# Powers of a recurrence moved from VectorE to GpSimd, and Toeplitz products moved ahead of the group statistics

## The edit

- The chain that makes the powers is issued by GpSimd in place of VectorE, same operations and same order, except that VectorE computes the reciprocal of |A|^2.
- VectorE takes the statistics of the first 12 of 16 slices of x, waits for the end of the chain on GpSimd, makes the taps, and then takes the last 4 slices. The loads of x are issued in another order, with two semaphores.
- TensorE's products that turn the rows stand ahead of both products of the statistics and of the column sums. ScalarE's copies of them, and a scaling of the GLU weights (128 x 4096) that it takes over from VectorE, stand ahead of its square root.

```diff
@@ gpsimd
+                link = Chain(pool, s.s4)
+                pool.wait_ge(s.s4_in, 96)
+                pool.wait_ge(s.exps, 2)
...
+                for _ in range(DBL):
+                    link(pool.tensor_scalar(br, er, 2.0, None, ALU.add))
+                    cmul(y1, y2, er, ei, br, ei, x1, x2)
+                    link(pool.tensor_copy(er, y1))
+                    link(pool.tensor_copy(ei, y2))
...
+                m = 1
+                while m < Q:
...
+                    cmul(flat(t.vr, m, m), flat(t.vi, m, m), flat(t.vr, 0, m), flat(t.vi, 0, m), wide(10), wide(11),
+                         flat(t.v1, 0, m), flat(t.v2, 0, m))
+                    if 2 * m < Q:
+                        cmul(y1, y2, wr, wi, wr, wi, x1, x2)
...
+                powers.append(link.n)
@@ scalar
-                act.wait_ge(s.masks, 7)
-                act.wait_ge(s.gn_var, 1)
-                act.activation(t.dev[:, :], bank[1][:, 0:HB], ACT.Sqrt, bias=w.lneps[:, :]).then_inc(s.gn_sqrt, 1)
                 for n in range(4 * CH):
                     act.wait_ge(s.flip_ps, n + 1)
...
+                act.wait_ge(s.wts_in, 16 * 9)
+                act.activation(w.glu_hi[:, :, :].rearrange("p c n -> p (c n)"), t.wglu[:, :, :].rearrange("p c n -> p (c n)"), ACT.Copy, scale=WSC).then_inc(s.exps, 1)
+                act.wait_ge(s.masks, 7)
+                act.wait_ge(s.cs, 1)
+                act.activation(t.dev[:, :], bank[1][:, 0:HB], ACT.Sqrt, bias=w.lneps[:, :]).then_inc(s.gn_sqrt, 1)
@@ tensor
                 pe.wait_ge(s.masks, 7)
...
                 for c in range(CH):
                     pe.wait_ge(toep_in[c], 16 * 4)
...
+                pe.wait_ge(s.gn_mean, 1)
+                pe.matmul(bank[0][:, 0:HB], t.pairavg[:, :], t.gms[:, 0, :], start=True, stop=True).then_inc(s.gn_mean, 1)
+                pe.wait_ge(s.gn_mean, 3)
+                pe.matmul(bank[1][:, 0:HB], t.pairavg[:, :], t.gms[:, 1, :], start=True, stop=True).then_inc(s.cs, 1)
@@ vector
...
+                link(dve.reciprocal(t.inv[:, :, :], t.inv[:, :, :]))
                 for k in range(HB):
-                    if k % 4 == 0:
-                        dve.wait_ge(s.x_in, 16 * 8)
+                    dve.wait_ge(x_in[k // 8], 16 * 4)
+                    if k == HB - 4:
+                        dve.wait_ge(s.s4, powers[0])
+                        for c in range(CH):
+                            link(dve.tensor_reduce(t.kp[:, c, Q:2 * Q], t.vr[:, :, c, :], AX.X, ALU.add))
...
-                link(dve.tensor_scalar(w.glu_hi[:, :, :], t.wglu[:, :, :], WSC, None, ALU.mult))
+                dve.wait_ge(s.exps, 3)
```

More of the change, by code:

```diff
@@ L119, in prepare @@
             cim=([P, CH, N2], F32), dskip=([P, CH], F32), dt=([P, CH], F32),
-            c16=([P, 12, CH, N2], F32), vr=([P, Q, CH, N2], F32), vi=([P, Q, CH, N2], F32),
+            inv=([P, CH, N2], F32), sq=([P, CH, N2], F32), c16=([P, 12, CH, N2], F32), vr=([P, Q, CH, N2], F32), vi=([P, Q, CH, N2], F32),
             v1=([P, Q, CH, N2], F32), v2=([P, Q, CH, N2], F32), kp=([P, CH, KPW], F32),
@@ L124, in prepare @@
             csum=([P, C], F32), flip=([P, P], F32), rows=([P, 2, Q, 2 * Q], F32)))
-        s = sems(nc, ctx, "prep", "x_in s4_in wts_in masks exps gn_mean gn_var gn_sqrt dve kp_ready kp_out toep_in0 toep_in1 toep_in2 toep_in3 flip_ps flip_sb cs fold")
+        s = sems(nc, ctx, "prep", "x_in0 x_in1 s4 s4_in wts_in masks exps gn_mean gn_sqrt dve kp_ready kp_out toep_in0 toep_in1 toep_in2 toep_in3 flip_ps flip_sb cs")
+        x_in, powers = [s.x_in0, s.x_in1], []
         toep_in = [s.toep_in0, s.toep_in1, s.toep_in2, s.toep_in3]
@@ L135, in _ @@
                     sp.dma_start(dst[:, :, :], src.rearrange("(c p) n -> p c n", p=P)).then_inc(s.s4_in, 16)
-                for h in range(2):
-                    for k in range(0, HB, 4):
+                for k in range(0, HB, 4):
+                    for h in range(2):
                         sp.dma_start(t.xall[C * h:C * h + C, k:k + 4, :],
-                                     i.x[HB * h + k:HB * h + k + 4].rearrange("b c h w -> c b (h w)")).then_inc(s.x_in, 16)
+                                     i.x[HB * h + k:HB * h + k + 4].rearrange("b c h w -> c b (h w)")).then_inc(x_in[k // 8], 16)
                 sp.wait_ge(s.kp_ready, 1)
@@ L177, in _, with sl, tt, cmul @@
                                    pattern=[[-Q, 4], [1, Q]], channel_multiplier=1).then_inc(s.masks, 1)
+                link = Chain(pool, s.s4)
+                def sl(k):
+                    return t.c16[:, k, :, :]
+                def tt(out, a, b, op):
+                    link(pool.tensor_tensor(out, a, b, op))
+                def cmul(o_r, o_i, a_r, a_i, b_r, b_i, x1, x2):
+                    tt(x1, a_i, b_i, ALU.mult)
+                    tt(x2, a_r, b_i, ALU.mult)
+                    tt(o_i, a_i, b_r, ALU.mult)
+                    tt(o_i, o_i, x2, ALU.add)
+                    tt(x2, a_r, b_r, ALU.mult)
+                    tt(o_r, x2, x1, ALU.subtract)
@@ new lines, in _ @@
+                pool.wait_ge(s.s4_in, 96)
+                pool.wait_ge(s.exps, 2)
+                link(pool.tensor_scalar(t.are[:, :, :], t.are[:, :, :], -1.0, None, ALU.mult))
+                dtb = t.dt[:, :].unsqueeze(2).to_broadcast([P, CH, N2])
+                zr, zi, er, ei, x1, x2, y1, y2, br, bi, wr, wi = [sl(k) for k in range(12)]
+                DBL = 10
+                for o, a in ((zr, t.are), (zi, t.aim)):
+                    tt(o, a[:, :, :], dtb, ALU.mult)
+                    link(pool.tensor_scalar(o, o, 2.0 ** -DBL, None, ALU.mult))
@@ new lines, in _ @@
+                link(pool.tensor_scalar(er, zr, 1.0 / 6, 1.0, ALU.mult, ALU.add))
+                link(pool.tensor_scalar(ei, zi, 1.0 / 6, None, ALU.mult))
+                for k in (5, 4, 3, 2):
+                    cmul(y1, y2, er, ei, zr, zi, x1, x2)
+                    link(pool.tensor_scalar(er, y1, 1.0 / k, 1.0, ALU.mult, ALU.add))
+                    link(pool.tensor_scalar(ei, y2, 1.0 / k, None, ALU.mult))
+                cmul(y1, y2, er, ei, zr, zi, x1, x2)
+                link(pool.tensor_copy(er, y1))
@@ new lines, in _ @@
+                link(pool.tensor_copy(ei, y2))
+                for _ in range(DBL):
+                    link(pool.tensor_scalar(br, er, 2.0, None, ALU.add))
+                    cmul(y1, y2, er, ei, br, ei, x1, x2)
+                    link(pool.tensor_copy(er, y1))
+                    link(pool.tensor_copy(ei, y2))
+                link(pool.tensor_scalar(bi, t.aim[:, :, :], -1.0, None, ALU.mult))
+                cmul(y1, y2, er, ei, t.are[:, :, :], bi, x1, x2)
+                pool.wait_ge(s.dve, 5)
@@ new lines, in _ @@
+                tt(y1, y1, t.inv[:, :, :], ALU.mult)
+                tt(y2, y2, t.inv[:, :, :], ALU.mult)
+                cmul(t.vr[:, 0, :, :], t.vi[:, 0, :, :], t.cre[:, :, :], t.cim[:, :, :], y1, y2, x1, x2)
+                link(pool.tensor_scalar(wr, er, 1.0, None, ALU.add))
+                link(pool.tensor_copy(wi, ei))
+                m = 1
+                while m < Q:
+                    flat = lambda a, lo, n: a[:, lo:lo + n, :, :].rearrange("p t c n -> p t (c n)")
+                    wide = lambda k: t.c16[:, k, :, :].rearrange("p c n -> p (c n)").unsqueeze(1).to_broadcast([P, m, CH * N2])
+                    cmul(flat(t.vr, m, m), flat(t.vi, m, m), flat(t.vr, 0, m), flat(t.vi, 0, m), wide(10), wide(11),
+                         flat(t.v1, 0, m), flat(t.v2, 0, m))
+                    if 2 * m < Q:
+                        cmul(y1, y2, wr, wi, wr, wi, x1, x2)
+                        link(pool.tensor_copy(wr, y1))
+                        link(pool.tensor_copy(wi, y2))
+                    m *= 2
@@ L196, in _ @@
                 pe.wait_ge(s.masks, 7)
[L197 to L208, removed]
                 for c in range(CH):
@@ L222, in _ @@
                         mm.then_inc(s.flip_ps, 1)
+                pe.wait_ge(s.gn_mean, 1)
+                pe.matmul(bank[0][:, 0:HB], t.pairavg[:, :], t.gms[:, 0, :], start=True, stop=True).then_inc(s.gn_mean, 1)
+                pe.wait_ge(s.gn_mean, 3)
+                pe.matmul(bank[1][:, 0:HB], t.pairavg[:, :], t.gms[:, 1, :], start=True, stop=True).then_inc(s.cs, 1)
+                pe.wait_ge(s.kp_ready, 2)
+                for c in range(CH):
+                    mm = pe.matmul(bank[2][:, 0:C], t.onesq[:, :], w.wc[:, c, 0:C], start=(c == 0), stop=(c == CH - 1))
+                mm.then_inc(s.cs, 1)
+                for c in range(CH):
+                    mm = pe.matmul(bank[3][:, 0:1], t.wdec2[:, c, :], t.bet[:, c:c + 1], start=(c == 0), stop=(c == CH - 1))
+                mm.then_inc(s.cs, 1)
             @block.vector
@@ L226, in _ @@
                 link = Chain(dve, s.dve)
[L228 to L241, removed]
@@ L243, in _ @@
                 link(dve.memset(t.kp[:, :, :], 0.0))
                 dve.wait_ge(s.s4_in, 96)
[L245 to L297, removed]
```

(20 more changed lines are left out.)

## The program it belongs to

```python
v: mean and variance over each pair of channels and all pixels      # _gn, G=32 groups of 64 channels
dt = jnp.exp(log_dt)
A = -jnp.exp(A_log_real) + 1j * A_imag                # [512, 4]
dtA = A * dt[:, None]
Bd = (jnp.exp(dtA) - 1.0) / A
vand = jnp.exp(dtA[:, :, None] * jnp.arange(32))
K = 2.0 * jnp.einsum('dn,dnl->dl', Cc * Bd, vand).real
```

## Baseline

| quantity | value |
| --- | --- |
| time, median of 3 runs | 4364.31 us (4363.96 to 4368.05) |
| profiled execution, its own time | 4371.12 us |
| span of that execution | 4369.6 us |
| PE busy | 3607.3 us (83%) |
| DVE busy | 2433.1 us (56%) |
| ACT busy | 1850.9 us (42%) |
| POOL busy | 657.9 us (15%) |
| busy in the first 120 us: DVE | 75.68 us |
| busy in the first 120 us: POOL | 8.89 us |

### Profiler output for the unedited kernel

The page is one execution under the profiler, slowest core; times in us unless marked ns, Lnnn a source line. Parts: engine busy times, 40 slices in busy tenths (PEclk is TensorE's granted clock), DMA queues, the critical chain, the costliest instruction groups (busy, mean ns, idle before and its releaser), DMA issues. The chain is left out here.

```text
span 4369.6 us, 105195 instructions
## 1 busy us (share of the span) xinstructions
PE 3607.3 (83%) x42910; PEld 1883.5 (43%) x42910; DVE 2433.1 (56%) x3169; ACT 1850.9 (42%) x3379; POOL 657.9 (15%) x845
## 2 busy tenths in 40 slices
PE   0489999999999999999996558999899987555554
PEld 0144444444444444444442236777655553233332
DVE  6356666566665665666652676555788875221221
ACT  0334445444454444454442324554455544233332
POOL 0101111111111111111100213122344430000000
PEclk9689999999999999999998769999999999555555
DMA  6422323233233332333310510000000000000000
GB/s 121 100 75 75 76 71 93 68 77 81 70 88 84 76 80 71 73 89 74 73 51 10 121 34 3 3 3 3 11 19 14 19 15 0 1 19 0 19 19 19
DMA packets 95256, 218.43 MB, mean 50 GB/s; under 512 B 38843, under 2 KB 47171, under 8 KB 94883
## 3 DMA queue, kind: packets, MB, share of 16 engines
q1 hardware_dynamic: 65379, 124.35, 12.2%
q0 software_dynamic: 29504, 88.48, 8.2%
HBM read 49.06 MB, written 25.37 MB: 17 GB/s over the span
## 5 line engine op out<-in xcount | busy, mean ns | idle before, releaser
L450 PE MATMUL ps<-conv_hi,cw_glu_hi 128*128 128x512 f16 x2048 | 779.7, 381 | 4.7 <-DVE conv_lo L681 4.7
L451 PE MATMUL ps<-conv_lo,cw_glu_hi 128*128 128x512 f16 x2048 | 777.5, 380 | 0.0
L452 PE MATMUL ps<-conv_hi,cw_glu_lo 128*128 128x512 f16 x2048 | 777.4, 380 | 0.0
L1870 PE MATMUL ps<-rn_yx,fw_vw 128*32 128x32 f32 x4096 | 331.4, 252 | 298.5 <-ACT rn_yx L1882 296.3
L691 DVE SCALAR_TENSOR_TENSOR conv_th<-ps,cw_bglu,conv_th 128x512 f32<-128x512 f32 x256 | 192.2, 751 | 432.1 <-PE ps L452 430.9
L379 POOL DMA_DIRECT2D conv_zb<-conv_zt x384 | 194.2, 512 | 1494.9 <-PE ps L435 876.4
L1870 PEld LDWEIGHTS ps<-rn_yx,fw_vw 128*32 128x32 f32 x4096 | 193.5, 141 | 436.5 <-ACT rn_yx L1882 434.1
L1882 ACT ACTIVATE rn_yx<-ps 64x32 f32<-64x32 f32 x1024 | 195.6, 191 | 432.7 <-PE ps L1870 432.7
L450 PEld LDWEIGHTS ps<-conv_hi,cw_glu_hi 128*128 128x128 f16 x2048 | 200.2, 98 | 344.3 <-DVE conv_sv L695 62.9
L435 PE MATMUL ps<-conv_zb,cw_toep 64*32 64x64 f32 x8192 | 286.4, 219 | 73.3 <-DMA conv_za<-conv_zt 64.3
L435 PEld LDWEIGHTS ps<-conv_zb,cw_toep 64*32 64x32 f32 x8192 | 245.8, 107 | 183.7 <-issue 183.7
(11 more groups left out here) (345 smaller groups left out, 6378.2 us busy)
## 6 DMA issues: line engine op xcount, KB each, us to landing
conv_za<-conv_zt SPq DMA_DIRECT2D x128, 264.0 KB, 4.4
conv_zb<-conv_zt POOLq DMA_DIRECT2D x128, 264.0 KB, 4.8
conv_za<-conv_zt SPq DMA_DIRECT2D x256, 131.9 KB, 5.4
conv_zb<-conv_zt POOLq DMA_DIRECT2D x256, 131.9 KB, 5.5
prep_xall<-in_x_dram SPq DMA_DIRECT2D x8, 1024.0 KB, 30.1
conv_xin<-in_x_dram SPq DMA_DIRECT2D x32, 256.0 KB, 3.5
conv_xo<-in_x_dram POOLq DMA_DIRECT2D x64, 128.0 KB, 2.7
conv_tokens<-conv_xo POOLq DMA_DIRECT2D x64, 128.0 KB, 2.4
```

What stands on the lines that cost most here:

```text
L450: pe.matmul(o, w.glu_hi[:, k, col], t.hi[:, par, k, tok], start=(k == 0), stop=False)
L451: pe.matmul(o, w.glu_hi[:, k, col], t.lo[:, par, k, tok], start=False, stop=False)
L452: mm = pe.matmul(o, w.glu_lo[:, k, col], t.hi[:, par, k, tok], start=False, stop=(k == CH - 1))
L1870: mm = pe.matmul(ps[k:k + Q, n % 8, 0:B], f.vw[:, k:k + Q], t.yx[:, n, :], start=True, stop=True)
```

## Timing with the edit

New time over old: 1.0035, so close to no change.

The changed kernel took 4380.89 us (median of 6 runs, 4376.23 to 4385.03), the kernel before 4364.19 us beside it (6 runs, 4359.47 to 4368.05). The ratio is 1.0035 with a 95% interval of 1.0024 to 1.0045, a loss of about 15 us with an interval of 10.5 to 19.6 us (ratio less one, times 4364 us). The profiled executions, from which the rows come, were timed at 4380.97 us for the changed kernel and 4371.12 us for the kernel before.

What follows compares the result with a forecast made beforehand. The preparation's serial chain was taken to set the time: taps at about 80 us plus 55 us behind them, stage end about 135.5 us in place of 131.9, +4 us, thus 4368 us, range 4358 to 4386 us.

Steps and rivals of the forecast that it cites:

- the gain: In the preparation: row products no longer wait behind the statistics, as about 20 us of VectorE's statistics run beside the powers.
- GpSimd's slower chain: Powers in the preparation: 216 operations on GpSimd take some 62 us, so the taps leave at about 80 us, 13 us later.
- the tail behind the rows: Statistics' products, square root, weight splits and column sums now follow the turned rows: 18.1 us plus 1 us, used as 19.5 us.
- the path behind the taps: From the taps leaving to the end of the preparation: transfers, last products and statistics' tail, 55 us together.
- The way of the taps to HBM: First step after the taps leave, in the preparation: 2 us to HBM.
- the transfers of the rows: After the taps reach HBM: four tiles of rows at 6.7 us each, 27 us, with 1 us of start.
- the last products: TensorE's last products, after the transfers of the rows and before the statistics' tail: 5.5 us.
- the scaling of the GLU weights on ScalarE: In the preparation: moving the weight scaling to ScalarE was taken as neutral.
- GpSimd's pace: GpSimd's operations in the powers: 1.7 ns an element, fixed 0.18 us, and 0.06 us for each semaphore step.
- a straight line: Estimate for GpSimd from 617 ns at 256 elements and 1050 ns at 512: 1.7 ns an element plus fixed 0.18 us.
- the likeliest outcome: Whole kernel: stage end +4 us, 4368 us, no measurable difference (within 0.2%), chance 0.50.
- The way to the other side: GpSimd's powers at 0.05 us more for each dependent operation: taps at 91 us, kernel 4379 us; slower had chance 0.38.

Runs made afterwards that it cites:

- the second set of runs: The three follow-up kernels timed beside the kernel before on one chip, where the kernel before took 4369.85 us (median of 23 runs).

## Afterwards

### Why the kernel became slower, and what the prediction had right and wrong

**The main cause.** The preparation is a serial chain that ends the stage, and the change made its first link longer. The powers of the recurrence are 216 dependent operations; on GpSimd they took 69.6 us, and the taps that follow them left 20.8 us later (87.79 us in place of 66.97 us). With the powers put back on VectorE and everything else of the change kept, the taps left at 66.10 us, the convolution's first transfer came at 120.25 us in place of 142.66 us (0.8 us of it because the chain began sooner, at 15.61 us and not at 16.39 us), and the time was 0.9976 of the kernel before (0.9966 to 0.9987), in place of 1.0035. The pace of GpSimd's dependent small operations is thus the cause of the loss in the order that the change gives to the other engines.

**What turned the delay into time.** In the old order most of it was hidden. With the powers on GpSimd but the old order on TensorE and ScalarE, the stage ended only 5.9 us late for taps that were 20.6 us late (ratio 1.0021, 1.0011 to 1.0031), because the turned rows waited for the statistics and the column sums anyway. The new order starts at the taps: what comes behind them took nearly the same time in both runs that have it (54.9 us with GpSimd, 54.2 us with VectorE), so 21.7 us at the taps were 22.4 us at the end. The two halves of the change are worth +5.9 and -11.6 us alone, and +10.8 us together, not their sum of -5.7 us.

**Right that the gain is spent, wrong about where it comes from.** The prediction let about 20 us of VectorE's statistics run beside the powers, took that for the gain, and said that it is spent on GpSimd's slower chain and on the tail behind the rows. Both costs were there. But 12 of the 16 slices ran beside the powers, 14.4 us of work (9.59 plus 4.85), and that overlap is not what gained: the last four slices still wait for the taps, and TensorE left the statistics standing from 94 to 123 us. With the powers on VectorE and all 16 slices run after the taps, so without any of this overlap, the kernel was at its fastest, 0.9976. The gain came with the new order on TensorE, whose row products no longer wait for the statistics at all.

**Right in the sum: the path behind the taps.** It was put at 55 us, and the trace has 54.9 us. Part of that is luck. The way of the taps to HBM was put at 2 us and took 2.8 us (87.79 to 90.62), the transfers of the rows at 28 us with their start and took 28.8 us (90.62 to the last tile's products at 119.44), and the last products at 5.5 us, which took 3.64 us; the three misses nearly cancel. The tail was 19.6 us, from the end of the rows (119.44 plus 3.64 us) to the first transfer (142.66 us). The prediction added 1 us to 18.1 us and then used 19.5 us, and its 80 and 55 us make 135 us where it wrote 135.5 us; both slips are small. Within the tail, taking the scaling of the GLU weights on ScalarE as neutral held only by balance. VectorE lost 2.3 us of work from the tail, and ScalarE put 3.61 us ahead of the square root, which ended 5.8 us after the mean's product began (128.57 plus 0.27, less 123.02). In the kernel before that took 3.5 us, from 87.69 us to the end of this row:

```profile
90.94 0.27 ACT L187 ACTIVATE prep_dev<-ps,cw_lneps 128x16 f32<-128x16 f32 x1
```

No run moves the scaling alone.

**Wrong in size, and the step that failed: GpSimd's pace.** From two groups of 256 and 512 elements, 617 and 1050 ns, the prediction drew a straight line, added 0.06 us for each semaphore step, which no row of the kernel before shows, and came to 62 us for the chain and taps at 80 us. It was 69.6 us and 87.8 us. In this view of GpSimd alone are the length of the chain, its busy time with its 216 operations, then the granted clock of TensorE, the DMA share and GB/s:

```profile
16.39:85.94 69.55, 52.91 (x216) 1.00 0.54 111
```

Of the 7.6 us that are missing, 3.9 us lie in the busy time (52.9 us where the line gives 49.0 us) and 3.7 us between the operations (16.6 us, or 0.077 us a step, for 13.0 us). By shape, 5.9 us lie in the 192 operations of 16 elements: 0.298 us each (69.6 us less the wide ones, by 192) where the line and the step give 0.267 us. The other 1.7 us lie in the 24 wider ones, 12.4 us for 10.7. The line was drawn from shapes at least sixteen times as large as most of those that it had to price, and an error of 0.03 us counts some 200 times. Nor did it price its own shape here: 256 elements took 724 ns in the chain, where the group that it was drawn from had 617 ns; why is not shown. The slope measured in the chain is 2.1 ns for an element (724 less 222 ns, by 240), where the line had 1.7. The Trainium skill's GPSIMD Engine Reference, section 3.1 (Elementwise, side-by-side cycle accounting), has about 2.6 cycles for each element of a two-input operation; at the 1.2 GHz that it uses there this is an estimate of 2.2 ns, and the trace's 2.1 ns agree with it. The same section has GpSimd 1.96 times as slow as VectorE at 2048 elements, which no run here shows; from start to start it was 1.43 times at 16 elements here (0.300 to 0.210 us), so a chain of small dependent steps loses less than that figure says, but all of it lands on the path.

**Wrong: the likeliest outcome.** A stage end 4 us later, 4368 us and no measurable difference, was forecast; it ended 10.8 us later, and the kernel took 4380.89 us, 1.0035 of the time before. That is within the stated range, 4358 to 4386 us, near its upper end, and slower had a chance of 0.38. That the mistake in GpSimd's pace is what put the stage's end past the forecast is seen by putting the measured taps into the same sum: 87.8 plus 55 us is 142.8 us, and the trace has 142.66 us. The way to the other side that the prediction named, taps at 91 us and 4379 us for 0.05 us more an operation, is what came about in kind, with 0.035 us more an operation (7.6 us by 216) and taps at 87.8 us. That its time comes so near to 4380.89 us is in part luck: a stage end 10.8 us later makes 4375 us, and the other 5.9 us are in no step of that sum.

**Overlooked: the new order's tail could be cut.** The prediction took the 19.5 us behind the rows as given with the change, and within the change as it stands they are. They came from where two small products stood in TensorE's program. With these ahead of the rows (and ScalarE's square root and scaling ahead of its copies), GpSimd's powers unchanged, the first transfer came at 126.17 us and the ratio was 0.9988 (0.9979 to 0.9998). No run has both the powers on VectorE and this shorter tail.

**Open.** The medians of the two kernels differ by 16.7 us where the stage's end moved by 10.8 us. The interval, 10.5 to 19.6 us, holds 10.8 us only at its edge. The two profiled executions differ by 9.9 us in span and by hardly anything behind the stage, but they are not alike: the one of the kernel before took 4371.12 us, 6.9 us above the median of its six runs and above the longest of them, the one of the changed kernel took 4380.97 us, its median. So the traces can't show whether the other 5.9 us lie behind the preparation. In the second set of runs the kernel before took 4369.85 us, 5.7 us more than in the first, as much as is missing here; whether these microseconds belong to the change stays open.

### What to carry to other kernels

An engine that is free is not yet a good home for a chain of small dependent operations: price it from start to start at the very shape of the chain, and multiply by its length, before the overlap is counted as a gain. When two halves of a change touch the same serial path, time them apart: here one was a gain and the other a loss, and each was read from where the path's links stood (taps, end of the rows, first transfer) better than from the total. And an engine's program order is a dependency: products that were ready at 94 us waited until 123 us, for nothing but their place in the queue.

### What the runs showed of the hardware that was not expected

The column sums and the decoder's bias, eight products that the profile has as 16 instructions, took 1.97 plus 1.81 us behind VectorE's tail in the changed kernel and 1.10 plus 1.00 us right behind the rows, with the statistics' products ahead of the rows. The windows have the span, the busy us and instructions of PE, PEld, DVE, ACT and POOL, then the granted clock, the share of the DMA engines and GB/s. In the changed kernel:

```profile
137.00:141.20 4.20, 3.57 (x16) 3.49 (x16) 0.51 (x3) 0.00 (x0) 0.00 (x0) 0.50 0.00 0
```

and with the statistics' products ahead of the rows:

```profile
122.70:124.70 2.00, 1.98 (x20) 1.86 (x16) 0.00 (x0) 0.60 (x1) 0.00 (x0) 1.00 0.00 0
```

The second stretch also holds the last four of the rows' products. The granted clock was 0.50 (1.2 GHz) in the first, after TensorE had idled for 13 us, and 1.00 (2.4 GHz) in the second, right behind 3.64 us of products without a gap. The same products were 1.7 us shorter there (3.78 less 2.10, the sums of the two rows). The clock's record doesn't account for all of it, though. In the kernel before they took the same 1.97 and 1.81 us after 12.7 us of idle time, and the granted clock of that stretch reads 1.00:

```profile
102.30 1.97 PE L204 MATMUL ps<-cw_wc,prep_onesq 128*128 128x64 f32 x8 [12.74 <-DVE prep_wdec L341]
...
104.06 1.81 PE L207 MATMUL ps<-prep_bet,prep_wdec 128*128 128x1 f32 x8
```

```profile
102.00:106.00 4.00, 3.70 (x20) 3.69 (x24) 0.34 (x2) 0.00 (x0) 0.00 (x0) 1.00 0.00 0
```

The other two kernels, in which TensorE had idled for 12.7 and 13.1 us, have the same durations again, once at a recorded 1.00 and once at 0.50. What is shown is the duration, 0.56 of the length behind busy time (2.10 by 3.78) of that behind idle time, in one kernel against four.

GpSimd and VectorE did not slow each other down here. In the changed kernel one doubling of the chain on GpSimd takes 2.68 us (from 30.75 to 33.43 us) while VectorE idles, and 2.67 us (from 36.09 to 38.76 us) while VectorE takes the statistics of x. VectorE needed 9.59 us for 16 of its statistics, 0.60 us each, as for the 32 in 19.08 us of the kernel before, with GpSimd idle.
